# Order of the row chunks in the four expert stages of a sparse vision block: alternating, or fixed chunks first

## The edit

`ORDERS` gives, for each segment, the order in which a stage takes its chunks. Before, it is 0, 8, 1, 9, ... for both kinds in turn; after, it is 0, 1, 2, ..., that is all 8 fixed chunks and then all spare ones. The spare sets are numbered in the same order as before, and which engine copies which pair is unchanged.

```diff
-ORDERS = [[c for p in zip(range(FIXED), range(FIXED, n)) for c in p] + list(range(n - FIXED, FIXED)) + list(range(2 * FIXED, n)) for n in CHUNKS]
+ORDERS = [list(range(n)) for n in CHUNKS]
```

## What the kernel has to compute

```python
w_fk, _ = topk_sparsify(softmax(logits_fk), 4)       # 4 of 128 weights for each token
w_rk, _ = topk_sparsify(softmax(logits_rk), 4)
all_h = einsum('bsd,ndr->bsnr', x, f_know)           # feature neurons, 192 -> 128
h = einsum('bsnr,bsn->bsr', all_h, w_fk)
all_out = einsum('bsr,nrd->bsnd', h, r_know)         # restore neurons, 128 -> 192
out = einsum('bsnd,bsn->bsd', all_out, w_rk)
```

## Where the time went without the edit

| what | value |
| --- | --- |
| median of 3 runs | 648.23 us |
| the profiled execution's own time | 647.2 us |
| its span | 645.4 us |
| PE busy | 425.3 us (66%) |
| DVE busy | 338.4 us (52%) |
| ACT busy | 250.8 us (39%) |
| POOL busy | 368.2 us (57%) |
| share of the chain that ended last: POOL, issue, PE, DMA | 20%, 18%, 15%, 5% |

### One profiled run, no edit

How to read it: one execution, slowest core, us unless ns; L and a number is a source line. 1 busy time by engine, 2 the same in 40 slices (tenths; PEclk the granted TensorE clock), 3 DMA queues, 4 the chain that set the end, 5 groups by cost and what they waited for, 6 DMA issues and landing times.

```text
span 645.4 us, 16775 instructions
## 1 busy us (share of the span) xinstructions
PE 425.3 (66%) x5533; PEld 309.3 (48%) x5533; DVE 338.4 (52%) x1273; ACT 250.8 (39%) x743; POOL 368.2 (57%) x578
## 2 busy tenths in 40 slices
PE   3899999999997475309996898900187724874000
PEld 2788888888885231107675676600043312442000
DVE  2568878888886469972433443400252322662232
ACT  0425445444453200006665467600177723674000
POOL 1234545445453227777710777776777777771773
PEclk9999999999998555558999699955599867998555
DMA  7113466766753299238974578599878735895332
GB/s 212 46 38 95 148 222 212 253 221 212 259 168 96 73 203 252 77 113 237 279 227 148 160 212 245 183 339 425 332 247 258 229 117 176 269 298 188 100 93 59
DMA packets 60729, 124.56 MB, mean 193 GB/s; under 512 B 13351, under 2 KB 31317, under 8 KB 59957
## 3 DMA queue, kind: packets, MB, share of 16 engines
q1 hardware_dynamic: 46325, 88.43, 43.6%
q0 software_dynamic: 10880, 22.30, 11.7%
q10 hardware_dynamic: 3456, 12.98, 5.7%
HBM read 71.74 MB, written 51.94 MB: 192 GB/s over the span
## 4 chain that ended last, share of the span: by engine, by line
POOL 20%; issue 18%; PE 15%; DMA 5%; ACT 4%; DVE 4%; POOLq 1%; ACTq 1%; DVEq 0%; SPq 0%
POOL xs L1142 10%; POOL G L1147 9%; PE PB L626 9%; PE PB L608 4%; DMA G<-ys,IDX 2%; ACT ROOM L748 1%; DMA G<-zs,IDX 1%; ACT X L342 1%; ACT XBT L740 1%; DMA zs<-ROOM 1%; DMA ROOM<-xs 1%; ACT W L342 1%; DVE H L1076 1%; ACTq L329 0%; DVE RA L970 0%
## 5 line engine op out<-in xcount | busy, mean ns | idle before, releaser
L608 PE MATMUL PB<-CST,ROOM 128*96 128x128 f32 (+1 forms) x396 | 76.6, 308 | 83.9 <-issue 46.2
L626 PE MATMUL PB<-W,XBT 96*32 96x128 f32 (+1 forms) x2080 | 101.8, 329 | 33.4 <-ACT XBT L740 22.8
L608 PEld LDWEIGHTS PB<-CST,ROOM 128*96 128x96 f32 (+1 forms) x396 | 42.7, 140 | 120.2 <-issue 99.8
L1147 POOL DMA_INDIRECT G<-ys,IDX x68 | 69.3, 1019 | 47.5 <-DMA ys<-ROOM 27.1
L1142 POOL DMA_INDIRECT xs<-X,IDX x68 | 68.6, 1008 | 34.8 <-issue 33.3
L626 PEld LDWEIGHTS PB<-W,XBT 96*32 96x32 f32 (+1 forms) x2080 | 57.9, 117 | 62.7 <-ACT XBT L740 32.4
L1147 POOL DMA_INDIRECT G<-zs,IDX x68 | 68.3, 1004 | 34.1 <-issue 33.8
L748 ACT COPY ROOM<-PB 128x256 f32<-128x256 f32 (+1 forms) x132 | 56.3, 426 | 63.9 <-PE PB L626 56.0
L1142 POOL DMA_INDIRECT xs<-HSTG,IDX x68 | 67.5, 993 | 23.0 <-issue 20.1
L740 ACT COPY XBT<-PB 96x512 f32<-96x512 f32 (+1 forms) x132 | 63.2, 479 | 36.8 <-PE PB L608 34.5
L1099 POOL TENSOR_TENSOR W<-W 119x1 f32<-119x1 f32 x38 | 8.7, 229 | 97.4 <-DVE W L882 81.6
(11 more groups left out here) (162 smaller groups left out, 831.0 us busy)
## 6 DMA issues: line engine op xcount, KB each, us to landing
ROOM<-xs SPq DMA_DIRECT2D x33, 384.0 KB
zs<-ROOM SPq DMA_DIRECT2D x33, 384.0 KB
W<-rknow SPq DMA_DIRECT2D x4, 3072.0 KB, 25.6
ys<-ROOM SPq DMA_DIRECT2D x33, 256.0 KB
ROOM<-xs SPq DMA_DIRECT2D x33, 256.0 KB
W<-xt SPq DMA_DIRECT2D x19, 357.0 KB, 4.1
xs<-G ACTq DMA_DIRECT2D x12, 544.0 KB, 3.6
W<-fknow SPq DMA_DIRECT2D x16, 384.0 KB, 5.9
```

What stands on the lines that cost most here:

```text
L608: last = tr(PB[g % 2][0:st.m, t * 128:(t + 1) * 128], XB[:, c % NX, at:at + st.m], ID)
L626: last = mm(PB[2 + n % 4][b * BS:(b + 1) * BS, g * st.n:(g + 1) * st.n], XBT[0:st.m, n % 2, col:col + BS], w[:, at:at + st.n], start=(cc = ...
L1147: pool.indirect_dma_start(out=G[:, t % 3, k, 0:cols], out_offset=None, in_=src, in_offset=bass.IndirectOffsetOnAxis(ap=IDX[:, t, q, k:k + ...
```

## Measured

The edit cost 1.7% of the run time.

| | before | after |
| --- | --- | --- |
| median, us | 648.63 | 659.51 |
| lowest to highest of 4 runs, us | 648.06 to 649.69 | 659.18 to 659.92 |
| the profiled execution's own time, us | 647.2 | 659.56 |
| its span, us | 645.4 | 657.8 |
| ratio, 95% interval | | 1.0166, 1.0149 to 1.0184 |

A forecast was written before the change was run, and what follows sets the result against it. The first feature stage and last restore stage set the time, the middle two running beside GpSimd's chain. 648.2 + 4.5 (first) + 2 (last) = 654.7 us; predicted 654.5 us, range 646.5 to 664.0.

The forecast's parts named there:

- First stage: First feature stage: spare units come at VectorE's pace; some 9 of 14 pairs not hidden, 9 x 0.5 = 4.5 us slower.
- the pace of 2.1 us: First feature stage: spare units' semaphores about 2.1 us apart, at VectorE's pace, except where ScalarE's copy holds all up.
- One reading of the forecast: First feature stage before: a unit every 1.58 us, but where ScalarE also copies a pair, the next is 5.8 us away.
- Middle: Two middle stages have slack: VectorE blocks before its sums but is back before GpSimd wants the sum; no cost.
- Last stage: Last restore stage: first 16 units without copies, then 7 VectorE pairs, and 5 ScalarE pairs in 16 units; 2 us slower.
- The way to the other side: Whole kernel: ScalarE's pauses hide VectorE's copies, TensorE stops waiting early in last stage; some 646 us; over 0.3% faster, 0.15.
- Its first half: ScalarE's pauses hide all of VectorE's copies; part of the case for some 646 us, not sized alone.
- The second half: TensorE no longer waits for copies at the last restore stage's start; part of the case for some 646 us.

## Review

### Why the prediction's direction and range held, and where its steps failed

The forecast was 654.5 us (646.5 to 664.0), slower; 659.51 us was measured. The direction and the range held; the loss of 10.9 us was 1.7 times the 6.3 us forecast, and the steps behind it were in good part others.

**The main cause** is that all spare units, which need copied weights, now stand together at the end of each stage, and that the engines that copy hold TensorE up there. Of the 12.4 us between the two profiled executions, longer matmuls at a lower granted clock have the largest share. In the first and the last stage the same matmuls take 58.42 us against 56.54 and 46.34 us against 42.15, 6.1 us more, with the granted clock at 0.91 against 0.93 and 0.80 against 0.90. TensorE's waits in these stages grow by 2.1 and 0.5 us. GpSimd's chain between them grows by 3.4 us, by a late sum. The 4.2 us of the last stage stand clear of the scatter: three executions with the old order there lie between 40.87 and 43.30 us, two with the new one at 46.34 and 46.06. The 1.9 us of the first stage do not, as an execution with the old order there had 58.01 us; but 1.55 us of them lie in one period of four spare units, at a granted clock of 0.81, where the old order had 1.00.

Which engine brings this about was tested by cutting the copies to 16 columns. With ScalarE's cut, the fixed-first kernel takes 649.49 us and the alternating one 643.76: the order then costs 5.7 us in place of 10.9, with some us of scatter, and in the stretches of the two outer stages 1.1 us in place of 4.0 and 0.5 in place of 4.6. So in the first and the last stage most of the loss hangs on ScalarE's copies. In the last stage VectorE's have a part as well: with these cut instead the stretch was 2.5 us shorter, for which there is no alternating kernel to compare with. ScalarE evacuates every unit and, in the same program, copies one pair of weight sets in four (first stage) or in three (last stage), the second set of it just before the unit that needs it. Its pairs came once in 8 units of the first stage and now come once in 4.

**First stage: the right size from the wrong engine.** The forecast had 4.5 us there, 4.0 us were measured. It put them on VectorE: one unit to a pair in place of about two, so that spare units would come every 2.1 us in place of 1.58. It let ScalarE's pauses hide part of it. The runs showed the reverse: with VectorE's copies cut, the period of four spare units stayed at 7.90 us, and with ScalarE's cut it fell to 6.36, 1.59 for a unit, though VectorE copied at full width. No run shows the pace of 2.1 us for want of VectorE. VectorE's 1.84 us for a pair fit because only three pairs in four are its own: 5.5 us of copying in 6.36. The 4.0 us are 2.1 us of waits for ScalarE and 1.9 us of slower matmuls. That the size came out is luck: a cost that no run shows stood in for waits and a clock that the forecast had not priced.

One reading of the forecast was wrong besides. It took the unit behind ScalarE's pair to be 5.8 us away, from a chain of work that leaves TensorE where ScalarE holds it up. TensorE's timeline before has two more units in that gap:

```profile
313.75 1.08 PE L626 MATMUL PB<-W,XBT 96*32 96x128 f32 x32
...
316.06 1.08 PE L626 MATMUL PB<-W,XBT 96*32 96x128 f32 x32 [0.66 <-ACT XBT L740]
...
318.03 0.64 PE L626 MATMUL PB<-ROOM,XBT 96*32 96x128 f32 x16 [0.32 <-ACT XBT L740]
```

Three units take the 5.8 us, where 4.7 would do, so a pair of ScalarE's costs about 1 us and not 4. Its price grows to 1.6 us where the pairs come every 4 units, and that growth was left out of the sum.

**Middle: a step that failed.** The forecast said that VectorE, which blocks in front of its sums until the first spare sets are used, comes back before GpSimd wants the sum. It came back 2.87 us late. It stood 16.93 us until TensorE was in its second spare unit, at about 390 us, and then had two pairs to copy, the second behind a unit that itself waited for ScalarE. GpSimd issues from there on almost without a pause, so the wait is not won back; a later wait, for the last sum of the first segment, grows from 2.54 to 3.05 us besides. The stretch is 3.4 us longer in the full change, and 3.2 us longer with the new order in the second feature stage alone. The forecast called slack what it had not worked out for the one sum that comes right behind the stop.

**Last stage: mis-sized, and for want of the clock.** The forecast put 2 us here, for the copies; 4.6 us were measured, and 4.2 us with the new order in this stage alone. Waits grew by 0.5 us only, since TensorE no longer stands 2.8 us for VectorE early in the stage. The rest is the clock, of which the forecast had no term. In two windows of the stage's second half, before and after (us, busy of PE, PEld, DVE, ACT, POOL, then granted clock, DMA share, GB/s):

```profile
570.00:578.00 8.00, 6.16 (x106) 3.23 (x95) 5.12 (x22) 5.86 (x19) 6.17 (x7) 1.00 0.88 301
578.00:586.00 8.00, 5.63 (x88) 2.88 (x83) 5.69 (x24) 4.53 (x15) 2.47 (x3) 0.98 0.74 242
```

```profile
578.00:586.00 8.00, 7.31 (x90) 3.33 (x89) 6.65 (x26) 5.25 (x17) 6.17 (x7) 0.76 0.72 229
586.00:594.00 8.00, 5.70 (x58) 2.32 (x54) 6.56 (x26) 5.44 (x19) 4.90 (x5) 0.67 0.71 223
```

Before, the engine runs at 2.4 GHz through nearly all of these; after, it has stretches at the lower level, 1.2 GHz. In the windows around them the clock was 0.81 from 586 to 594 us before, and 0.81 from 570 to 578 and 0.91 from 594 to 602 after. What TensorE did ahead of them: its waits had moved from both halves of the stage (5.1 and 5.6 us) to the second (2.8 and 8.3 us). Lighter copies bring most of the busy time back, to 43.21 us at 0.84 with ScalarE's cut (42.70 us at 0.87 in the alternating kernel with the same cut) and to 44.17 us at 0.86 with VectorE's, so the copies are behind most of it. It was not isolated which gap makes the clock fall. Low windows stand in the last stage of the other kernels too: 0.60 with ScalarE's cut, 0.57 with VectorE's, and 0.79 in both executions that had the old order there and the new one in a feature stage. The Trainium skill, in "TensorE: Matmul & The Clock Gate", Part 1, says that the gate is set by how busy the engine has lately been. The trace agrees in direction: TensorE waited 8.3 us in place of 5.6 in the second half of the stage, and the granted clock of the whole stage was 0.80 against 0.90.

**The way to the other side** was that ScalarE's pauses hide VectorE's copies and that TensorE no longer waits for copies early in the last stage, for some 646 us. Its first half came true in the first stage, where cutting VectorE's copies left the period at 7.90 us, but the pauses are themselves the loss there. In the other two stretches that cut gave 2.1 and 2.5 us back; the alternating kernel with the same cut was not run, so how much of this is the order's stays open. The second half came true, with 2.8 us, and longer matmuls and later waits cost more.

### What to carry to other kernels

When units that need a helper's work are gathered at the end of a stage, the helper's mean load stays and its load there doubles; price it for each helper, and first for the engine that also stands in the unit's own path. In the first stage here ScalarE's copies added waits, and VectorE's, which are far more, added none. And look where TensorE's waits will lie, not only at their sum: in the last stage they moved together, the clock was lower there, and the longer matmuls cost 4.2 us where the waits grew by 0.5. Where an engine waits for buffers ahead of an unrelated task in its program, find out when the first buffer comes free in the new order: it sets when that task runs.

### What the runs showed of the hardware

In the first stage the granted clock fell inside work, with no wait of TensorE over 0.9 us just ahead of it. After the change, TensorE was busy for 6.71 of the 8 us from 330 to 338, at 1.00, with single waits of at most 0.85 us from then on, and between 338 and 346 us the clock was 0.81 on average. Four units took 9.45 us there in place of 7.90. Between two executions the place differs: with the new order in the first stage alone the clock was 0.78 from 322 to 330 and 0.79 from 330 to 338 us, and that stage took 72.8 us in place of 71.3. The busy time of the last stage was 42.15, 40.87 and 43.30 us in the three executions with the old order there (before, and the new order in the first or in the second feature stage alone), and 46.34 and 46.06 us in the two with the new one. With the first stage the range of the old order is wider: 56.54, 56.59 and 58.01 us, against 58.42 and 59.99 for the new.
